# The rank-eight factors of four tiles in one strip of 32 rows: one transpose a sequence, and products of 32 rows against zero-padded constants

## The edit

The factors of the four even tiles of a sequence stand side by side in one strip of 32 columns of `x_row`, those of the odd tiles in another, and each strip stands twice. One transpose a sequence then gives all weights, `xT` has 128 columns and not 512, and ScalarE copies 128 columns. A product takes all 32 rows of its strip; the constant rows of `extra` get one copy for each `q`, in which the eight rows of `q` hold the constants and the other 24 are zero. GpSimd no longer sets `x_row` to zero at the start, but sets `extra` (128 x 4,096 elements) to zero at its first step with a middle part (step 1), and SyncE waits for that before it copies the first constant rows. SyncE issues 15 copies of eight half rows where it issued three copies of eight rows, with a semaphore for each `q`. VectorE writes as many elements of `x_row` as before, in another layout.

```diff
-        extra = sb("extra", [P, L], F32R)
+        extra = sb("extra", [P, NT // 2, L], F32R)
-        xT = [sb(f"xT{p}", [P, NT // 2 * P], F32R) for p in range(2)]
+        xT = [sb(f"xT{p}", [P, P], F32R) for p in range(2)]
-        x_row = sb("x_row", [P, NT, 2, XW], F32R)
+        x_row = sb("x_row", [P, 2, 2, NT // 2, NX], F32R)
...
+            sp.wait_ge(extra_zeroed, 1)
             sp.wait_ge(base_hi_set, 2)
...
             sp.wait_ge(row0_in, 16 * NX)
-            for i in range(1, 4):
-                sp.dma_start(extra[XW * i:XW * i + NX, :].bitcast(F32), extra[0:NX, :].bitcast(F32)).then_inc(rows_in, 16)
+            for q in range(NT // 2):
+                for k in range(q == 0, 4):
+                    row, cols = XW * k + NX * q, slice(512 * (k % 2), 512 * (k % 2 + 1))
+                    sp.dma_start(extra[row:row + NX, q, cols].bitcast(F32), extra[0:NX, 0, cols].bitcast(F32)).then_inc(rows_in[q], 16)
...
-            pool.memset(x_row[:, :, :, :].bitcast(F32), 0.0)
...
-            pool.wait_ge(zeros_set, 1)
-            pool.memset(x_row[:, :, :, 0:2].bitcast(F32), 1.0).then_inc(zeros_set, 1)
+            pool.memset(x_row[:, :, :, :, 0:2].bitcast(F32), 1.0).then_inc(zeros_set, 1)
...
                 if in_step(1, g, u):
+
+                    pool.memset(extra[:, :, :].bitcast(F32), 0.0).then_inc(extra_zeroed, 1)
                     pool.wait_ge(half_set, 1)
...
-                    nc.scalar.copy(xT[pb][:, :], et_ps[:, :]).then_inc(xt_kept, 1)
+                    nc.scalar.copy(xT[pb][:, :], et_ps[:, 0:P]).then_inc(xt_kept, 1)
...
-                nc.vector.tensor_copy(x_row[:, :, :, 2:4], both(beta).unsqueeze(3).to_broadcast([P, NT, 2, 2])).then_inc(x_step, 1)
+                nc.vector.tensor_copy(x_row[:, :, :, :, 2:4], twice(beta)).then_inc(x_step, 1)
...
-                    if q == 0 and in_step(2, g, u):
-                        pe.wait_ge(rows_in, 48)
+                    if in_step(2, g, u):
+                        pe.wait_ge(rows_in[q], 16 * (4 - (q == 0)))
...
                     for k in range(4):
-                        rows = slice(XW * k, XW * k + NX)
-                        ins = mm(o_ps[:, k, :], xT[u][rows, P * q:P * (q + 1)], extra[rows, 512 * (k % 2):512 * (k % 2 + 1)],
+                        rows = slice(XW * k, XW * (k + 1))
+                        ins = mm(o_ps[:, k, :], xT[u][rows, :], extra[rows, q, 512 * (k % 2):512 * (k % 2 + 1)],
                                  start=(k >= 2), stop=(k < 2))
...
-                    for q in range(NT // 2):
-                        last = tr(et_ps[:, P * q:P * (q + 1)],
-                                  x_row[:, 2 * q:2 * q + 2, :, :].bitcast(F32).rearrange("p i d x -> p (i d x)"), ident_sb[:, :])
-                    last.then_inc(xt_done, 1)
+                    tr(et_ps[:, 0:P], x_row[:, :, :, :, :].bitcast(F32).rearrange("p i d q x -> p (i d q x)"),
+                       ident_sb[:, :]).then_inc(xt_done, 1)
```

More of the change, by code:

```diff
@@ L236, in tower_kernel @@
         g_lo_set = sem("g_lo_set")
-        row0_in, rows_in = sem("row0_in"), sem("rows_in")
+        row0_in = sem("row0_in")
+        rows_in = [sem(f"rows_in{q}") for q in range(NT // 2)]
+        extra_zeroed = sem("extra_zeroed")
         acf_done = sem("acf_done")
@@ L317, in row_in @@
             def row_in(n, row):
-                sp.dma_start(extra[n:n + 1, :].bitcast(F32), row.bitcast(F32)).then_inc(row0_in, 16)
+                sp.dma_start(extra[n:n + 1, 0, :].bitcast(F32), row.bitcast(F32)).then_inc(row0_in, 16)
             sp.dma_start(ids_sb[:, :], ids).then_inc(ids_in, 16)
@@ L811, in variance, with in_strips, twice @@
                     nc.vector.tensor_reduce(in_pairs(quad[:, :])[:, pairs], products, AX.X, ALU.add).then_inc(quad_ready, 1)
-                def both(col):
-                    return col[:, :].unsqueeze(2).to_broadcast([P, NT, 2])
+                def in_strips(col):
+                    return col[:, :].rearrange("p (q two) -> p two q", two=2).unsqueeze(2).to_broadcast([P, 2, 2, NT // 2])
+                def twice(col):
+                    return in_strips(col).unsqueeze(4).to_broadcast([P, 2, 2, NT // 2, 2])
                 def scale_h():
@@ L822, in scale_h @@
                     nc.vector.reciprocal(inv_a[:, :], a_sb[pb][:, :]).then_inc(x_step, 1)
-                    nc.vector.tensor_copy(x_row[:, :, :, 2:4], both(beta).unsqueeze(3).to_broadcast([P, NT, 2, 2])).then_inc(x_step, 1)
+                    nc.vector.tensor_copy(x_row[:, :, :, :, 2:4], twice(beta)).then_inc(x_step, 1)
                     dve.wait_ge(x_step, 3 * b + 1)
-                    nc.vector.tensor_copy(x_row[:, :, :, 5:7], both(inv_a).unsqueeze(3).to_broadcast([P, NT, 2, 2])).then_inc(x_step, 1)
+                    nc.vector.tensor_copy(x_row[:, :, :, :, 5:7], twice(inv_a)).then_inc(x_step, 1)
                     dve.wait_ge(x_step, 3 * b + 2)
-                    nc.vector.tensor_tensor(x_row[:, :, :, 4], both(beta), x_row[:, :, :, 2].bitcast(F32), ALU.subtract)
+                    nc.vector.tensor_tensor(x_row[:, :, :, :, 4], in_strips(beta), x_row[:, :, :, :, 2].bitcast(F32), ALU.subtract)
                     dve.wait_ge(x_step, 3 * b + 3)
-                    nc.vector.tensor_tensor(x_row[:, :, :, 7], both(inv_a), x_row[:, :, :, 5].bitcast(F32),
+                    nc.vector.tensor_tensor(x_row[:, :, :, :, 7], in_strips(inv_a), x_row[:, :, :, :, 5].bitcast(F32),
                                             ALU.subtract).then_inc(x_ready, 1)
```

## The program it belongs to

```python
emb = wte[shifted ids]                       # 16 shifts x 64 features
h   = tanh(x @ w1 + b1)                      # 64 wide
h   = h @ w2 + b2                            # 1,024 logits a token
h   = h + attn(layernorm(h))                 # autocorrelation, top 6 delays, softmax, sum
h   = h + ffn(layernorm(h))                  # x @ W.T + bias + a sum of 16 low-rank updates
```

## Where the time went without the edit

| what | value |
|---|---|
| median of 3 timed runs | 399.74 us (399.21 to 400.48) |
| span of the profiled execution, first to last instruction | 397.5 us |
| mean granted TensorE clock in it | 0.996 |
| PE busy | 380.2 us (96%) |
| DVE busy | 276.3 us (70%) |
| ACT busy | 246.3 us (62%) |
| POOL busy | 214.7 us (54%) |
| chain that ended last | PE 84%, POOL 6%, issue 4%, DVE 2%, DMA 2% |

### Its profile

The page is one execution under the profiler, slowest core; times in us unless marked ns, Lnnn a source line. Parts: engine busy times, 40 slices in busy tenths (PEclk is TensorE's granted clock), DMA queues, the critical chain, the costliest instruction groups (busy, mean ns, idle before and its releaser), DMA issues.

```text
span 397.5 us, 6799 instructions
## 1 busy us (share of the span) xinstructions
PE 380.2 (96%) x1908; PEld 276.5 (70%) x1908; DVE 276.3 (70%) x602; ACT 246.3 (62%) x362; POOL 214.7 (54%) x284
## 2 busy tenths in 40 slices
PE   1998999999999999999999999999999999999993
PEld 1554567777778777777777777777777777777662
DVE  2855567686868777786868687777868696876752
ACT  2524465766667666757666676667576666765642
POOL 6745748475574748374665747473846654312200
PEclk9999999999999999999999999999999999999998
DMA  9793045545545555555455455555554654445475
GB/s 213 216 353 112 12 130 213 187 192 206 209 174 211 192 221 224 211 202 207 172 212 223 157 208 205 221 224 202 200 215 166 223 213 155 203 195 240 194 307 215
DMA packets 28692, 79.86 MB, mean 201 GB/s; under 512 B 7194, under 2 KB 8490, under 8 KB 28676
## 3 DMA queue, kind: packets, MB, share of 16 engines
q1 hardware_dynamic: 23968, 75.19, 48.2%
q0 software_dynamic: 4096, 4.20, 5.3%
q10 hardware_dynamic: 612, 0.27, 0.4%
HBM read 12.40 MB, written 67.12 MB: 200 GB/s over the span
## 4 chain that ended last, share of the span: by engine, by line
PE 84%; POOL 6%; issue 4%; DVE 2%; DMA 2%; SPq 0%; POOLq 0%; DVEq 0%
PE o_ps L1099 46%; PE conv_ps L1190 13%; PE o_ps L1125 7%; PE conv_ps L1196 7%; POOL gathered L405 5%; PE sum_ps L1164 2%; PE sum_ps L1176 2%; PE mix_ps L1176 2%; PE sum_ps L1138 2%; PE et_ps L1144 2%; PE et_ps L1154 2%; DMA extra<-extra 1%; DVE obuf L718 1%; DMA ids_sb<-in_ids 1%; POOL inv_std L440 1%
## 5 line engine op out<-in xcount | busy, mean ns | idle before, releaser
L405 POOL DMA_INDIRECT gathered<-in_wte,idx_now x128 | 128.0, 1000 | 44.1 <-issue 34.3
L518 ACT ACTIVATE obuf<-o_ps,mean_sb,a_sb 128x512 f32<-128x512 f32 x128 | 99.7, 779 | 75.4 <-PE o_ps L1125 47.2
L718 DVE TENSOR_SCALAR obuf<-o_ps,a_sb,mean_sb 128x512 f32<-128x512 f32 x128 | 102.4, 809 | 58.5 <-PE o_ps L1099 33.0
L1099 PE MATMUL o_ps<-w_hi,u_hi 128*128 128x512 f32 x256 | 110.3, 431 | 0.0
L1099 PE MATMUL o_ps<-w_hi,u_lo 128*128 128x512 f32 x256 | 101.2, 395 | 0.0
L1099 PE MATMUL o_ps<-w_lo,u_hi 128*128 128x512 f32 x256 | 101.1, 395 | 0.0
L1190 PE MATMUL conv_ps<-et_hl,shift_hi 128*128 128x512 f32 x256 | 65.4, 397 | 0.8 <-DVE hT L797 0.8
L1099 PEld LDWEIGHTS o_ps<-w_hi,u_hi 128*128 128x128 f32 x256 | 48.1, 188 | 21.5 <-issue 12.6
L1190 PEld LDWEIGHTS conv_ps<-et_hl,shift_hi 128*128 128x128 f32 x256 | 48.1, 188 | 13.5 <-DVE hT L797 1.6
L1099 PEld LDWEIGHTS o_ps<-w_lo,u_hi 128*128 128x128 f32 x256 | 48.1, 188 | 11.6
L1099 PEld LDWEIGHTS o_ps<-w_hi,u_lo 128*128 128x128 f32 x256 | 48.3, 189 | 6.7
(11 more groups left out here) (133 smaller groups left out, 440.7 us busy)
## 6 DMA issues: line engine op xcount, KB each, us to landing
out<-obuf SPq DMA_DIRECT2D x127, 512.0 KB, 2.8
h_all<-in_wT SPq DMA_DIRECT2D x4, 1024.0 KB, 6.5
gathered<-in_wte,idx_now POOLq DMA_INDIRECT x128, 2.9
aT_sb<-in_aT SPq DMA_DIRECT2D x1, 1024.0 KB
bfT_sb<-in_bfT SPq DMA_DIRECT2D x1, 1024.0 KB, 12.2
obuf<-in_w SPq DMA_DIRECT2D x2, 256.0 KB, 7.3
lagged<-xbar_twice SPq DMA_DIRECT2D x1, 512.0 KB, 3.7
out<-obuf SPq DMA_DIRECT2D x2, 256.0 KB, 3.0
```

What stands on the lines that cost most here:

```text
L405: pool.indirect_dma_start(gathered[p][:, i, :], None, wte, bass.IndirectOffsetOnAxis(ap=idx_now[p][:, i:i + 1].bitcast(U32), axis=0),).the ...
L518: nc.scalar.activation(obuf[:, q, i % 2, 0:512], o_ps[:, 2 * (i % 2), :], ACT.Identity, bias=mean_sb[pc][:, i:i + 1], scale=a_sb[pc][:, i: ...
L718: nc.vector.tensor_scalar(obuf[:, q, i % 2, 512:L], o_ps[:, 2 * (i % 2) + 1, :], a_sb[pc][:, i:i + 1], mean_sb[pc][:, i:i + 1], ALU.mult, ...
L1099: last = mm(o_ps[:, 2 * (i % 2) + n, :], lhsT, rhs[:, 512 * n:512 * (n + 1)], start=(i % 2 == 0 and f == 0), stop=(i % 2 == 1 and f == len ...
```

## On the chip

New time over old: 0.9943, so faster.

| kernel | median | lowest to highest | span of the profiled execution |
|---|---|---|---|
| before | 399.73 us (6 runs) | 399.17 to 400.48 | 397.5 us |
| changed | 397.57 us (6 runs) | 396.54 to 398.50 | 395.6 us |

The ratio is 0.9943, with a 95% interval of 0.9925 to 0.9961: the change makes the kernel 0.6% faster, 2.2 us, where 4.7 us were forecast.

A forecast was written before the change was run, and what follows sets the result against it. TensorE, busy for 96% of the span, bounds the steps. 399.7 - 4.9 (transposes) = 394.9 us if GpSimd's gap takes the memset, about 399 us if not; predicted 395.0 us, range 393.6 to 399.3 us.

The forecast's parts named there:

- the sign: Whole kernel: faster than before, chance 0.74, against 0.18 within 0.3% and 0.08 slower.
- two cases: Start-up on GpSimd: 394.9 us if the idle gap takes the memset, thought more likely; about 399 us if not.
- The transposes are worth 0.33 us a sequence, 4.9 us in all: TensorE's chain in steady steps: three of four 0.11 us transposes go, in 15 of 16 sequences.
- Products of 32 rows cost what products of eight cost: TensorE's four rank-eight products, 0.43 us on the chain: same strips and 512 columns, so no change counted.
- The memset takes 3.6 to 4.2 us: GpSimd, step 1: setting 4,096 columns to zero, estimated from 0.53 us for 512 columns.
- In GpSimd's idle time the memset is free: GpSimd, between last gather (25.2 us) and instruction at 33.0 us: 7.8 us idle absorbs the memset; thought more likely.
- If the memset is held up, nearly all of its 4.2 us is paid: GpSimd's gap: what holds GpSimd also holds the memset, leaving only about 1 us won.
- A delay in the start-up is paid in full, at TensorE's wait for the constant rows: Start-up chain through GpSimd, ending in that TensorE wait: any delay there counts fully against the gain.
- The 15 copies cost nothing: SyncE: some 0.7 us each; first three as before, each later four need 2.8 us, less than between two TensorE uses.

## Looking back

### Why the prediction had the sign and half the size

The main cause of the outcome: one transpose a sequence and not four takes about 4.2 us out of the steps, and the start-up takes part of it back, because the memset that the change puts on GpSimd stands ahead of a load of code and puts off the chain of the first scale factors (`beta`). Measured: 397.57 us against 399.73 us; with the memset moved to VectorE 395.95 us at one place and 395.59 us at another; with four transposes put back into the changed kernel 401.72 us; with only the memset added to the kernel before 402.29 us. The prediction had two cases, 394.9 us where the memset is free (399.7 less 4.9 is 394.8) and about 399 us where it is paid; the measured time lies between them.

- **The transposes are worth 0.33 us a sequence, 4.9 us in all: right in kind, slightly high in size.** A steady step went from 21.91 to 21.59 us. From the first rank-eight products (those that use the factors) to the end the profiled executions took 344.5 to 344.7 us in the three kernels with four transposes, and 340.0 to 340.6 us in five executions with one, 4.2 us less on average. Putting the transposes back cost 4.4 us by the ratios.
- **Products of 32 rows cost what products of eight cost: right.** The median is 497 ns in both, and four of them hold the chain for 0.43 and 0.44 us. The Trainium skill, page "TensorEngine Tiling (Array Packing)", section "Tiling Modes", has a mode of four tiles of 32 rows that work independently of each other; the trace agrees, as four such products of 497 ns each were over in 0.51 us together with eight used rows and in 0.50 us with 32.
- **The memset takes 3.6 to 4.2 us: slightly high**, it took 3.54 us.
- **In GpSimd's idle time the memset is free: this step failed.** It did run where the idle time had been, from 24.41 to 27.95 us, and the idle time then followed it, 7.02 us long, up to 34.97 us where it had ended at 33.00 us. The prediction took 7.8 us without a shown cause for slack with a fixed end. It is work in program order: the built program has a load of a code library on GpSimd directly ahead of the small multiplication that makes the exponent -0.5 (`minus_half`), every trace has two MODIFY_POOL_CONFIG records at the start of the idle time, and the memsets, copies and gathers ahead of it ran without that load. With the multiplication moved to the start of GpSimd's program, the two records and 7.72 us of idle time stood ahead of it there, and no idle time behind the memset. The Trainium skill, page "GPSIMD Engine Reference", section "2.1 Instruction dispatch", says that the first call to a freshly loaded kernel pays a load of about 6 us for which the profile shows no instruction; the traces here agree in kind, with 7.0 to 9.5 us.
- **If the memset is held up, nearly all of its 4.2 us is paid: also too simple.** The prediction gave this case 399 us. The load of code took 7.8 to 9.5 us in the three traces in which it began at 24 or 25 us, and 7.0 to 7.8 us in the four in which it began at 27 or 28 us, behind the memset. So of the 3.5 us of the memset only 1.05 to 2.14 us reached the end of the load, in four pairs of profiles with and without it; in the first pair of profiles `beta` was ready 1.5 us later (42.83 and 44.34 us). Why the load is longer in some traces no run shows: begun at 1.1 us it took 7.72 us.
- **A delay in the start-up is paid in full, at TensorE's wait for the constant rows: wrong in place and size.** The wait moved, and the clock with it. In the changed kernel's first profile TensorE no longer waited for the constant rows; it idled 2.89 us (0.79 us before) for VectorE's sum in the convolution and then ran the twelve products that follow in 4.45 us at a mean granted clock of 0.62, between the levels of 1.2 and 2.4 GHz, and not in 3.00 us at 1.00, the level of 2.4 GHz. The first rank-eight products started 2.26 us later (52.96 and 55.22 us): the convolution started 1.54 us later and lost 1.45 us to the clock, and the way from its end to the rank-eight products was 0.73 us shorter, as TensorE had waited 0.59 us of it for the constant rows before.
- **The 15 copies cost nothing: right.** They issue at 10.12 / 15 = 0.67 us each. TensorE waited 0.21 us for one of them in one profiled execution of the changed kernel and not at all in the other; before, it waited 0.59 us. With all 15 copies in place and the memset on VectorE the kernel was 4.1 and 4.5 us faster than before, about what the transposes are worth.

What stays open is the exact price of the memset. Moving it to VectorE won 1.5 us, with a standard error of 0.5 us; all of the change but its fewer transposes cost 2.1 us (1.1 to 3.1 us); adding the memset to the kernel before cost 3.7 us (2.2 to 5.2 us), of which the one profile taken of that kernel shows 1.4 us. The start-up has two chains that end close together, GpSimd's scale factors and TensorE's products with the folded weights, and which of them is later changes from execution to execution. In the changed kernel's first profile the chain runs through the memset, the load of code and `beta`, and time is lost by an idle TensorE and its clock. In its second the chain runs through TensorE's products: TensorE had waited 4.4 us and not 2.0 us for ScalarE, and ScalarE for a small transfer (`b_col<-in_b`) until 11.5 us, long ahead of the memset. That made TensorE itself late, and its idle time before the twelve products was 1.12 us at a clock of 1.00.

### What to carry to other kernels

Idle time for which a profile shows no cause is not slack until it is known what ends it: if it is work in program order, whatever is put ahead of it moves it. Look in the chain of waits for queue instructions at the start of the idle time, and in the built program at what stands between the two instructions. Place one-time work on an engine whose idle time ends with a transfer that is seen in the trace. Split the time of such a change at a point where the start-up ends, here the first rank-eight products: in eight profiled executions the time behind that point followed the number of transposes within 0.6 us, while the point itself lay anywhere from 53.0 to 57.6 us.

### What the runs showed of the hardware

- GpSimd's load of code, from the end of the instruction ahead of it to the start of the one behind it, took 7.0 to 9.5 us in eight profiled executions. The two longest, 8.48 and 9.54 us, began at 24 us, while the large weight transfers still ran; that the transfers are the reason is not shown. Begun at 1.1 us it took 7.72 us. With the memset on VectorE the chain of waits still ran through it.
- The granted clock in the same twelve products of the convolution was 1.00 behind 0.79, 1.11 or 1.12 us of idle TensorE, 0.62 behind 1.82, 1.83 or 2.89 us, and 0.52 behind 2.56 us, where they took 5.14 us. So even the two kernels with the memset on VectorE lost 1.45 us there in their profiled executions, 4.44 and 4.46 us against 3.00 us.
- A memset of 128 x 4,096 elements took 3.54 us on GpSimd and 3.47 us on VectorE.
